# Attention: turns of maxima and outputs ahead of a step's lump of products on TensorE, and additions behind a step's maxima on VectorE

**Profiler page.** The page is one execution under the profiler, slowest core; times in us unless marked ns, Lnnn a source line. Parts: engine busy times, 40 slices in busy tenths (PEclk is TensorE's granted clock), DMA queues, the critical chain, the costliest instruction groups (busy, mean ns, idle before and its releaser), DMA issues. The chain is left out here.

```text
span 1184.4 us, 35889 instructions
## 1 busy us (share of the span) xinstructions
PE 1097.0 (93%) x8296; PEld 800.5 (68%) x8297; DVE 792.1 (67%) x2511; ACT 778.5 (66%) x1914; POOL 633.6 (53%) x658
## 2 busy tenths in 40 slices
PE   6999799699999999999999988899999999999999
PEld 3554356499999899999999978345455555455457
DVE  7876689644444444544444433799999899999933
ACT  3555367477778778887787766266666666666653
POOL 1444203277666566666665644376666666666620
PEclk9999899899999999999999999699999999999999
DMA  6555400188888878888888898355666556655413
GB/s 224 158 151 152 124 1 27 29 249 271 250 237 241 247 241 243 247 245 256 266 258 258 228 172 151 92 148 140 166 153 163 141 153 157 167 143 145 137 59 120
DMA packets 138651, 207.57 MB, mean 175 GB/s; under 512 B 21217, under 2 KB 111329, under 8 KB 138594
## 3 DMA queue, kind: packets, MB, share of 16 engines
q1 hardware_dynamic: 110114, 120.10, 32.9%
q0 software_dynamic: 27648, 86.02, 29.2%
q10 hardware_dynamic: 832, 0.79, 0.3%
HBM read 243.26 MB, written 63.97 MB: 259 GB/s over the span
## 5 line engine op out<-in xcount | busy, mean ns | idle before, releaser
L1003 POOL DMA_INDIRECT xb<-token_rows,idx_ring_x x320 | 304.0, 950 | 185.0 <-issue 144.4
L1034 PE MATMUL psum<-xTe,wgu 128*128 128x128 f32 x2560 | 341.9, 277 | 2.3 <-issue 1.2
L1621 POOL DMA_INDIRECT yg<-expert_rows,idx_ring x256 | 256.4, 1002 | 128.7 <-issue 47.3
L1034 PEld LDWEIGHTS psum<-xTe,wgu 128*128 128x128 f32 x2560 | 313.8, 193 | 4.8 <-issue 3.2
L1451 ACT ACTIVATE pT<-psum 128x384 f32<-128x384 f32 (+1 forms) x512 | 215.7, 467 | 143.9 <-PE psum L1330 136.7
L1516 DVE CUSTOM_DVE_ANT_0 masked<-psum,mask_q 128x384 f32<-128x384 f32 (+1 forms) x512 | 245.5, 518 | 19.9 <-PE psum L1337 17.0
L1131 DVE TENSOR_SCALAR ys<-psum,xb 128x256 f32<-128x256 f32 x320 | 154.8, 484 | 125.5 <-PE psum L1044 103.4
L1086 ACT COPY wgu<-wb 128x512 f32 x320 | 198.2, 620 | 21.3 <-DMA wb<-in_w_exp 9.6
L1044 PE MATMUL psum<-wb,aT 128*128 x640 | 192.9, 383 | 8.8 <-DVE ys L1131 7.1
L1122 DVE TENSOR_TENSOR aT<-gate,psum 128x128 f32<-128x128 f32 x320 | 92.1, 288 | 150.6 <-PE psum L1034 125.7
L1337 PE MATMUL psum<-qk 96*128 96x384 bf16 (+1 forms) x512 | 166.3, 327 | 26.2 <-DVE nmax L1516 13.5
(11 more groups left out here) (137 smaller groups left out, 1123.3 us busy)
## 6 DMA issues: line engine op xcount, KB each, us to landing
wb<-in_w_exp SPq DMA_DIRECT2D x320, 384.0 KB
expert_rows<-ys SPq DMA_DIRECT2D x160, 256.0 KB
qk<-q_parts SPq DMA_DIRECT2D x64, 128.0 KB
qk<-k_parts SPq DMA_DIRECT2D x64, 128.0 KB
q_parts<-wb SPq DMA_DIRECT2D x32, 192.0 KB, 2.8
k_parts<-wb SPq DMA_DIRECT2D x28, 192.0 KB, 2.8
token_rows<-rows SPq DMA_DIRECT2D x8, 640.0 KB, 3.9
xb<-token_rows,idx_ring_x POOLq DMA_INDIRECT x320
```

Source lines behind the costliest of these rows:

```text
L1003: nc.gpsimd.indirect_dma_start(out=xb[:, r, :], out_offset=None, in_=rows_d, in_offset=bass.IndirectOffsetOnAxis(ap=idx_ring[:, q, r:r + 1 ...
L1034: last = nc.tensor.matmul(banks[bank + r % 2][:, 0:P], wgu[:, r % NW, h, part * I:(part + 1) * I], xT[:, r % 2, h, :], start=(h == 0), sto ...
L1621: nc.gpsimd.indirect_dma_start(out=yg[:, h, k, :], out_offset=None, in_=y_d, in_offset=bass.IndirectOffsetOnAxis(ap=idx_ring[:, h, k:k + 1 ...
```

**Starting point.**

| what | value |
|---|---|
| measured, median of 3 | 1183.93 us |
| the profiled execution's own time | 1186.51 us |
| its span | 1184.4 us |
| PE busy over the span | 1097.0 us, 93% |
| DVE busy | 792.1 us, 67% |
| ACT busy | 778.5 us, 66% |
| POOL busy | 633.6 us, 53% |

**Task.**

```python
xn = _layernorm(x)                                  # x: 4 x 1024 x 256
# attention: 16 heads of 16, a band of 128 tokens to either side
attn = jnp.einsum('bhqd,bhkd->bhqk', q, k) / math.sqrt(DK)
attn = jnp.where(abs(idx[None, :] - idx[:, None]) > 128, -1e9, attn)
p = jax.nn.softmax(attn, axis=-1)
out = jnp.einsum('bhqk,bhkd->bhqd', p, v)
# ffn: router, 8 of 64 experts a token, and a shared expert
routed = jnp.einsum('bsei,eih->bsh', expert_act * router_mask[..., None], expert_down_k)
x = x + proj(out) + shared + routed
```

**Patch.** On TensorE the turns of a step are issued ahead of the lump of products, not behind it. On VectorE no addition stands between the maxima of a step any more: the step's four maxima come first, then the splitting of maxima (at steps 4 and 7), then the reader of a turned block, then the additions. The additions are also dealt out anew: before, the ten stood in steps 1, 2, 5 and 6; now two stand in step 0, two in step 1, one in step 2, and one, one, two and one in steps 4 to 7. What is computed is the same.

```diff
-    SUMS = {(1, 0): (0, 0), (1, 2): (0, 1), (2, 0): (0, 2), (2, 1): (0, 3), (2, 3): (0, 4),
-            (5, 0): (1, 0), (5, 2): (1, 1), (6, 0): (1, 2), (6, 1): (1, 3), (6, 3): (1, 4)}
+    SUMS = (((0, 0), (0, 1)), ((0, 2), (0, 3)), ((0, 4),), (), ((1, 0),), ((1, 1),), ((1, 2), (1, 3)), ((1, 4),))
...
@@ TensorE, one step
                     scores_k(g, q, j, hh)
                     if ahead is not None:
                         scores_q(g, qq, i, hh)
-                if exists:
-                    before_values(*before)
-                    for part in range(2):
-                        values(before[1], part)
                 if j == TURN_AT[M_LATE]:
                     turn_maxima(g * 2 + 2, 1, g, M_LATE)
...
                 if j == TURN_AT[M_EARLY] and not is_last(g):
                     turn_maxima(g * 2 + 3, 0, g, M_EARLY)
+                if exists:
+                    before_values(*before)
+                    for part in range(2):
+                        values(before[1], part)
@@ VectorE, one group
                     for hh in range(HG):
                         if not is_last(g):
                             maxima(g, j, hh)
-                        if (j, hh) in SUMS:
-                            combine(g, *SUMS[j, hh])
+                    if j == CUT - 1 and not is_last(g):
+                        split_maxima(g, 0)
+                    if j == TT - 1 and not is_last(g):
+                        split_maxima(g, 1)
                     if j == TURN_AT[M_LATE]:
                         copy_maxima(g, 1, g, M_LATE)
                     if j == TURN_AT[O_0] and not is_first(g):
                         normalise(g - 1, 0, g, O_0)
                     if j == TURN_AT[O_1] and not is_first(g):
                         normalise(g - 1, 1, g, O_1)
-                    if j == 4 and not is_last(g):
-                        split_maxima(g, 0)
                     if j == TURN_AT[M_EARLY] and not is_last(g):
                         copy_maxima(g + 1, 0, g, M_EARLY)
-                    if j == 7 and not is_last(g):
-                        split_maxima(g, 1)
+                    for sum_of in SUMS[j]:
+                        combine(g, *sum_of)
```

**Predicted.** Neither TensorE nor VectorE alone was taken to set attention's pace; mutual waits were most of what could be won. Removed waits of most of 1.0 us plus 0.4 us, less losses, net 0.5 us times 15 groups: 7 us, 1177 us (1166 to 1188).

**After the run.** New time over old: 1.0047, so close to no change.

The changed kernel takes 1190.19 us (median of 31 runs, 1186.67 to 1194.78); the kernel before takes 1184.61 us in the runs beside it. The ratio is 1.0047, with a 95% interval of 1.0037 to 1.0057: slower by 0.47%, some 5.6 us. The profiled execution took 1193.3 us (span 1191.4 us).

What follows compares the result with a forecast made beforehand.

Steps and rivals of the forecast that it cites:

- its term for VectorE's waits for scores: VectorE's waits for scores in attention, 8.3 us in 8.4 groups: of 1.0 us a group behind steps 7 and 0, most should go.
- The two waits that the prediction aimed at: VectorE's two waits for scores behind steps 7 and 0, about 0.5 us a group each; those steps now get additions.
- the one for outputs: VectorE's wait for turned outputs, 3.4 us in 8.4 groups: the turned block is ready earlier, which removes 0.4 us.
- The wait of 0.57 us behind step 3: Behind step 3, without an addition, VectorE idles some 0.6 us: its normalising ends before the lump and first scores do.
- The turn's wait: On TensorE, a turn before the lump must wait for its own step's second maximum: 0.1 to 0.3 us at four turns.
- the forecast net of 0.5 us a group: Gain left per attention group after the losses are set against the removed waits; times 15 full groups, 7 us.
- The other side of the prediction: TensorE pays turn waits in steps 2 and 3, two additions (1.4 us) outlast step 0's lump: 1192 us; slower 0.19.

**Why the prediction was wrong.**

The prediction was 1177 us, between 1166 and 1188, faster by 7 us. The kernel became slower by 5.6 us, 1190.2 us. The table has the two kernels and the six test kernels: the time as a ratio to the kernel before beside it, the median us of the 14 groups between the first and the last, the same 14 groups together, and TensorE's wait for the rows of maxima over the run. The loads left out are two of the eight that SyncE issues ahead of the rows.

| kernel | time | group | 14 groups | wait for rows |
|---|---|---|---|---|
| before | 1 | 23.86 | 335.1 | 1.7 |
| before, rows issued 1.3 us later | 1.0106 | 24.66 | 348.1 | 13.4 |
| changed | 1.0047 | 24.49 | 343.8 | 12.4 |
| only the turns ahead of the lump | 1.0098 | 24.71 | 346.8 | 1.6 |
| only the additions behind the maxima | 1.0028 | 24.27 | 340.6 | 12.2 |
| before, two of eight loads left out | 0.9990 | 23.85 | 333.7 | none |
| changed, two of eight loads left out | 1.0026 | 23.90 | 337.1 | none |
| only the additions behind the maxima, two of eight loads left out | 0.9978 | 23.79 | 333.3 | none |

- **The main cause of the miss: the change moved the waits between the two engines and removed none on balance.** With two loads left out of both kernels no wait for rows is left in either, and the change can be seen by itself: 1189.23 us against 1184.95 us (medians of 10 runs each), 4.3 us slower where 7 us faster was forecast (against the kernel before with all its loads, 1185.89 us, the ratio is 1.0026, 1.0009 to 1.0044). That is some 10 to 11 of the 12.6 us between forecast and result. **The step of the prediction that failed** is its term for VectorE's waits for scores: of 1.0 us a group most should go. They were 8.3 us in 200 us before and are 11.8 us in the changed kernel without the wait for rows, 1.4 us a group. The timeline of VectorE shows where they went. Before, in one group, the first maxima of steps 0 and 1, and a turned output:

```profile
958.53 0.42 DVE L1516 CUSTOM_DVE_ANT_0 masked<-psum,mask_q 128x256 f32<-128x256 f32 x1 [0.55 <-PE psum L1337]
960.67 0.56 DVE L1516 CUSTOM_DVE_ANT_0 masked<-psum,mask_q 128x384 f32<-128x384 f32 x1 [0.39 <-PE psum L1337]
970.07 0.26 DVE L1542 RECIPROCAL rec<-psum 128x16 f32<-128x16 f32 x1 [0.37 <-PE psum L1381]
```

In the changed kernel with two loads left out (its lines stand one later), the wait between 850 and 1050 us (total us, times, longest), and in one group the first maxima of steps 0, 3, 4 and 6:

```profile
DVE masked L1517 <- PE psum L1338: 11.8, 34, 0.6
...
983.39 0.42 DVE L1517 CUSTOM_DVE_ANT_0 masked<-psum,mask_q 128x256 f32<-128x256 f32 x1 [0.33 <-PE psum L1338]
992.43 0.56 DVE L1517 CUSTOM_DVE_ANT_0 masked<-psum,mask_q 128x384 f32<-128x384 f32 x1 [0.24 <-PE psum L1338]
995.73 0.56 DVE L1517 CUSTOM_DVE_ANT_0 masked<-psum,mask_q 128x384 f32<-128x384 f32 x1 [0.57 <-PE psum L1338]
1001.63 0.56 DVE L1517 CUSTOM_DVE_ANT_0 masked<-psum,mask_q 128x384 f32<-128x384 f32 x1 [0.23 <-PE psum L1338]
```

The two waits that the prediction aimed at did shrink, and so did the one for outputs. The wait of 0.57 us behind step 3, which has no addition, was foreseen at 0.6 us. The two of 0.24 us behind steps 2 and 5 stood in no term: these steps have a turn, VectorE reads it early now, and then waits through TensorE's lump for the next scores. With the turns behind the lump (only the additions moved, two loads left out) these three waits are absent, VectorE waits 2.6 us for scores in 200 us, and the ratio is 0.9978. So the half that costs is the turns ahead of the lump: 0.98% alone, and from 0.9978 to 1.0026 on top of the additions, with intervals that don't overlap (3.8 us over the 14 groups in the traces).

- **The turn's wait was named and sized too small for the sum.** It was estimated at 0.1 to 0.3 us at four turns, and the forecast net of 0.5 us a group comes out only if that is for all four together. TensorE idles 3.5 us ahead of the turns of maxima and 1.1 us ahead of those of outputs in 200 us of the changed kernel, 0.56 us a group; at the turn of step 5 in the timeline it is 0.23 us. With the additions where they were, it is up to 0.74 us at an output turn, since an addition of 0.68 us stands between the maxima that the turn waits for; with the turns alone ahead of the lump the kernel took 1198.1 against 1185.9 us.
- **The second cause, in no term of the sum: the rows of maxima come too late for step 0.** SyncE issues eight loads and four transfers of rows one behind the other, 8.2 us of issuing, from the end of step 4's scores on, and the next group's step 0 can't start without the last row. In the kernel before, TensorE's steps 5 to 7 took just as long as this chain (1.7 us of waiting in the whole run). The change shortens step 6 from 3.21 to 2.66 us and step 7, where there are no loads, from 2.88 to 2.64 us; the chain did not get shorter, and TensorE waits 12.4 us for it. With two loads left out the wait is gone, and a group falls from 24.49 to 23.90 us, while the same cut leaves the kernel before at 23.85. Two tiny transfers put ahead of the rows in the kernel before lengthen its group to 24.66 us and make it 12.4 us slower.
- **Why so little could be won.** VectorE is busy some 22 us of a group in each of these kernels (183.29 of 200 us in the kernel before, times 23.86 us, is 21.9; 185.82 of 200 us, times 23.79 us, is 22.1), and TensorE about as much (185.54 of 200 us before). That the work behind one step's maxima delays the first maxima of the next is seen where only the additions were moved: step 1, behind two additions, grew from 2.44 to 3.02 us.
- **Two halves.** Each half alone is slower (1.0098 for the turns, 1.0028 for the additions), and together they are 1.0047, with intervals of the two lesser ones that overlap. The additions behind the maxima soften what the turns cost, and bring the wait for rows.
- **The other side of the prediction** was put at 1192 us, by the wait ahead of a turn and by two additions that outlast the lump of step 0. The time came near it, and the wait ahead of a turn is part of it; but the wait for rows, which it did not name, is another part, so that the nearness of the number is partly luck.

Two things stay open. The first is how much of the 5.6 us the wait for rows is. By the 14 groups in the traces, leaving out two loads wins 6.7 us in the changed kernel; the timed ratios, 1.0047 and 1.0026 with intervals that overlap, put it at some 2.5 us, less than the 3 to 4 us that the change costs without it. Part of the gap is the traced execution: at 1193.3 us it is 3.1 us above the median of the changed kernel, and TensorE's clock fell to half in it three times (see the last section). Also, attention began 2.8 us earlier in it than in the trace before (first scores at 746.73 and 749.51 us), though nothing was changed ahead of it, so single traces differ by that much outside the stage. The second is why the rows are usable later after the change (2.1 us behind the last issue, against 1.6 us or less in the group shown), which was not isolated. In the changed kernel GpSimd's last gather of expert rows was issued together with the last rows:

```profile
954.29 2.68 SPq L1302 DMA_DIRECT2D qk<-nmaxT  x4
...
955.70 1.31 POOL L1621 DMA_INDIRECT yg<-expert_rows,idx_ring  x1 [0.30 <-issue]
```

With the rows issued later in the kernel before, the last gather was out 1.5 us ahead of the last row's issue, and step 0 began 1.3 us behind that issue:

```profile
963.72 2.70 SPq L1303 DMA_DIRECT2D qk<-nmaxT  x4
963.80 1.09 POOL L1625 DMA_INDIRECT yg<-expert_rows,idx_ring  x1 [0.34 <-issue]
...
967.67 0.28 PE L1349 MATMUL psum<-qk 98*128 98x256 bf16 x1 [0.85 <-DMA qk<-nmaxT]
```

The Trainium skill, "DMA: Bandwidth & Descriptors", section "Queues, rings and completion order", says that a transfer's completion count is written only after every earlier write of the same DMA engine, across its queues. By that rule a gather in flight holds back the count of a small transfer behind it, and the traces agree with it: 2.1 us with a gather just issued, 1.3 us without one. The kernel before shows the same within one trace: of its groups that waited for rows, step 0 began 1.3 us behind the last issue in the two whose last gather had been issued 0.9 us or more earlier, and 1.8 to 2.0 us behind it in the four whose last gather came 0.0 to 0.4 us ahead of it. If that is the reason, the change also made the chain longer, by moving the gathers in time; but no run here changed the gather alone.

**What to carry to other kernels.**

Before steps are shortened on the busiest engine, look for the chain through another queue that must close once in a cycle, and measure its slack: here eight loads ahead of four small urgent transfers left no slack at all (step 7 took 3.06 us with them and 2.88 us without), and what was gained in those steps turned into a wait. When work is put ahead of a block that needs nothing from the other engine, that block no longer hides the other engine's lag. And where both engines are busy for some 22 us of a 24 us group, as here, count a removed wait as a gain only after asking where the two engines meet next: in these kernels a new order of work moved the waits around, and the fastest of them, with two loads left out, was 0.2% faster.

**What the hardware showed that was not expected.**

Four transfers of rows, 1.5 or 2.5 KB each, take SyncE 2.68 us to issue, 0.67 us each, as long as four loads of 64 or 128 KB each (2.53 to 2.75 us): in this queue the number of transfers counts, not their size.

A wait for rows can also cost more than its own length. The clock of TensorE fell to half in the trace of the changed kernel for some microseconds behind the two longest waits for rows, of 1.33 us (at 811.67 us) and 1.15 us (at 983.75 us), and once more behind the attention stage. The columns are the busy us of PE, PEld, DVE, ACT and POOL, the granted clock, the DMA share and GB/s:

```profile
812.00:814.00 2.00, 2.00 (x17) 1.32 (x19) 1.20 (x5) 1.35 (x4) 1.61 (x2) 0.50 0.40 127
...
984.00:986.00 2.00, 1.76 (x21) 0.96 (x18) 1.53 (x9) 1.23 (x4) 1.34 (x2) 0.93 0.49 123
986.00:988.00 2.00, 2.00 (x14) 0.85 (x7) 1.54 (x4) 0.49 (x1) 1.70 (x2) 0.50 0.84 240
988.00:990.00 2.00, 2.00 (x16) 0.89 (x14) 1.43 (x7) 1.87 (x8) 1.39 (x3) 0.72 0.57 163
```

0.50 is 1.2 of 2.4 GHz. The group at 983.75 us took 25.73 us instead of 24.49 us. The other waits in this trace, up to 0.98 us, were not followed by this. But the length alone does not decide: in the kernel before with the rows issued later a wait of 1.02 us was followed by it and one of 1.39 us was not. From 780 to 1120 us the granted clock is 1.00 in each of the five traces with little or no wait for rows, the kernel before among them, and each of the three with 12 us or more of it has one or two such stretches.
